# New weights for spreading the wide score maxima over the feed-forward stage of a four-block sequence kernel

### What is the reference?

```python
scores = jnp.einsum('bghnd,bhsd->bghns', q, k)
attn = jax.nn.softmax(scores / SCALE, axis=-1)
out = jnp.einsum('bghns,bhsd->bghnd', attn, v)
...
return out @ Wo + bo
```

```python
hidden = jnp.einsum('bsd,df->bsf', x, W1) + b1
imag = w_imag * jnp.sin(theta + hidden * 0.1)
quantum_phase = jnp.cos(theta) * w_real + jnp.sin(theta) * w_imag
q = hidden + quantum_phase * imag * 0.1
act = jax.nn.relu(q)
return jnp.einsum('bsf,fd->bsd', act, W2) + b2
```

### Which lines change?

The weights by which `merge` deals out the wide maxima are changed. The number of maxima, the other keys and their order stay the same.

```diff
-WEIGHT = {"h0": 1.0, "h": 1.0, "w20": 0.45, "w2p": 0.45, "w2": 0.45}
+WEIGHT = {"h0": 0.52, "h": 0.52, "w20": 0.82, "w2p": 0.82, "w2": 0.82}
```

### Where does the old version spend its time?

The page is one execution under the profiler, slowest core; times in us unless marked ns, Lnnn a source line. Parts: engine busy times, 40 slices in busy tenths (PEclk is TensorE's granted clock), DMA queues, the critical chain, the costliest instruction groups (busy, mean ns, idle before and its releaser), DMA issues.

```text
span 7152.3 us, 119708 instructions
## 1 busy us (share of the span) xinstructions
PE 6524.7 (91%) x35616; PEld 3576.5 (50%) x35616; DVE 4913.2 (69%) x9803; ACT 3699.8 (52%) x4903; POOL 1215.2 (17%) x1826
## 2 busy tenths in 40 slices
PE   6899998999999999998999999999899999999998
PEld 5355373553636436364463644536445373453734
DVE  4857668576675766757667576675767757677575
ACT  3453745547455474544636446464464644646456
POOL 1013021120201203012030120202202021120212
PEclk9899999999999999999999999999999999999999
DMA  1301111020110201102011030110201103011020
GB/s 45 49 7 34 26 34 26 8 45 17 30 26 8 45 17 31 25 8 50 13 31 26 8 54 9 30 26 8 54 8 30 26 10 52 8 31 29 15 44 7
DMA packets 144387, 187.41 MB, mean 26 GB/s; under 512 B 32736, under 2 KB 76768, under 8 KB 143712
## 3 DMA queue, kind: packets, MB, share of 16 engines
q1 hardware_dynamic: 143712, 179.00, 13.5%
HBM read 124.38 MB, written 50.33 MB: 24 GB/s over the span
## 4 chain that ended last, share of the span: by engine, by line
PE 47%; issue 30%; DVE 9%; POOL 9%; ACT 2%; SPq 1%; DVEq 1%; DMA 0%; POOLq 0%; ACTq 0%
PE banks L1176 14%; PE bank L1390 10%; PE bank L1358 7%; DVE neg L1087 5%; PE banks L1378 4%; POOL r L736 4%; PE bank L1176 3%; PE bank L1289 2%; POOL ln_s L720 2%; PE banks L1187 2%; PE bank L1287 1%; PE bank L1187 1%; POOL xs L725 1%; POOL xf L730 1%; POOL ln_s L718 1%
## 5 line engine op out<-in xcount | busy, mean ns | idle before, releaser
L856 ACT ACTIVATE r<-banks 128x1024 f32<-128x1024 f32 x2048 | 2006.4, 1024 | 595.5 <-PE banks L1378 594.0
L1087 DVE TENSOR_REDUCE neg<-bank 128x1 f32<-128x512 f32 x2560 | 1647.6, 686 | 482.1 <-PE bank L1358 479.1
L1390 PE MATMUL bank<-r,v_aug 128*32 128x512 f32 x8192 | 1105.2, 613 | 10.1 <-ACT r L856 10.1
L1079 DVE TENSOR_REDUCE neg<-bank 128x1 f32<-128x1024 f32 x768 | 921.1, 1221 | 241.1 <-PE bank L1358 229.5
L718 POOL TENSOR_TENSOR ln_s<-ln_s,cols 128x1 f32<-128x1 f32 x512 | 131.1, 256 | 3723.9 <-DVE ln_s L953 3723.9
L1409 PE MATMUL banks<-r_a,w_f 128*128 128x512 f32 x1024 | 620.7, 698 | 26.4 <-DVE r L1134 26.0
L1422 PE MATMUL banks<-w_f,r 128*128 128x256 f32 x2048 | 519.3, 394 | 25.4 <-DVE r L1134 22.9
L736 POOL TENSOR_TENSOR r<-r 128x512 f32<-128x512 f32 x256 | 325.8, 1273 | 743.6 <-DVE r L1125 743.6
L1422 PEld LDWEIGHTS banks<-w_f,r 128*128 128x128 f32 x2048 | 367.1, 190 | 140.2 <-issue 65.0
L712 POOL TENSOR_TENSOR r<-r 128x256 f32<-128x256 f32 x256 | 197.9, 773 | 1132.6 <-DVE r L1024 1132.6
L873 ACT ACTIVATE r<-banks,cols 128x512 f32<-128x512 f32 x256 | 174.8, 683 | 380.2 <-PE banks L1409 376.3
(11 more groups left out here) (171 smaller groups left out, 11378.9 us busy)
## 6 DMA issues: line engine op xcount, KB each, us to landing
q_scratch<-q_parts SPq DMA_DIRECT2D x64, 512.0 KB, 4.2
q_first<-q_scratch SPq DMA_DIRECT2D x192, 128.0 KB, 4.4
q_second<-q_scratch SPq DMA_DIRECT2D x192, 128.0 KB, 6.1
q_own<-q_scratch SPq DMA_DIRECT2D x192, 128.0 KB, 7.2
q_late<-q_scratch SPq DMA_DIRECT2D x192, 128.0 KB, 6.4
xs<-x SPq DMA_DIRECT2D x64, 256.0 KB, 2.8
out<-xf SPq DMA_DIRECT2D x32, 512.0 KB, 3.0
w_f<-W SPq DMA_DIRECT2D x2, 1024.0 KB, 8.5
```

The costliest lines, as they stand in the source:

```text
L856: a(probs[:, 4 * (c % 2) + h, :], ps03[:, lo:lo + 2, :].rearrange("p a n -> p (a n)"), ACT.Exp, scale=1.0 / HD ** 0.5).then_inc(S["p"], 1)
L1079: last = v.tensor_reduce(neg[:, u % 2, n:n + 1], ps47[:, lo:lo + 2, :].rearrange("p a n -> p (a n)"), AX.X, ALU.max, negate=True).then_inc ...
L1087: v.tensor_reduce(neg2[:, n, r:r + 1], src, AX.X, ALU.max, negate=True).then_inc(S["mx"], 1)
L1390: last = mm(bank[7][32 * h:32 * h + 32, :], v_aug[:, TT * r + c, u % KV, :], probs[:, 4 * (c % 2) + h, r * HALF:(r + 1) * HALF], start=(c ...
```

### What were the times without the change?

| what | value |
|---|---|
| time, median of 3 runs | 7152.54 us (7146.04 to 7164.33) |
| profiled execution: its own time / span | 7154.02 us / 7152.3 us |
| granted TensorE clock, mean | 0.973 |
| PE busy | 6524.7 us (91%) |
| DVE (VectorE) busy | 4913.2 us (69%) |
| ACT (ScalarE) busy | 3699.8 us (52%) |
| POOL (GpSimd) busy | 1215.2 us (17%) |
| wide maxima, VectorE, x768 | 921.1 us, mean 1221 ns |
| hidden products, TensorE, 1024 matmul instructions | 620.7 us, mean 698 ns |
| result products, TensorE, 2048 matmul instructions | 519.3 us, mean 394 ns |
| chain that ended last | PE 47%, issue 30%, DVE 9%, POOL 9%, ACT 2% |

### Did it help?

New time over old: 0.9865, so faster.

The kernel with the new weights takes 7057.05 us (median, 7053.62 to 7058.98) against 7150.7 us before in the same comparison: a ratio of 0.9865, 95% interval 0.9848 to 0.9882, 94 us less.

A forecast was written before the change was run, and what follows sets the result against it. VectorE and TensorE were taken to limit the stage in turns, part by part. Net 2 us less in each of 15 turns, 30 us, plus 20 us from the clock: 7152 - 50 = 7102 us; predicted 7100 us, range 7030 to 7160.

The forecast's parts named there:

- Maxima move out of the hidden part, and TensorE then sets its pace.: First part of the stage: maxima fall from 25 to 14, TensorE sets the pace, about 32.5 us, 9 less.
- TensorE's price of a maximum: Any part of the stage: one maximum costs TensorE 0.42 us, from its start to that of the next product.
- The last part becomes VectorE's and takes 31 us.: Last part, result products alone: maxima from 10 to 20, VectorE 31.5 us against TensorE's 28.6; about 31 us, 6.5 more.
- The middle part hardly changes.: Middle part of the stage: maxima from 15 to 17, VectorE 27.7 us, still under 29.4; about +0.5 us.
- The clock gives back 1 to 2 us a turn.: Hidden part: lowered clock cost 5.7 us in one of two turns read; 1 to 2 us a turn back, 20 us.
- The way to the slower side.: Last part: TensorE's short stops lower its clock, backlog delays scores; 3 us more a turn, about 7175 us; slower 0.14.

### Why was the prediction right in its direction and too small in its sum?

The main cause of the measured 94 us: in the part of the stage that holds hidden products, VectorE was busy for 36.8 of 41.5 us and TensorE for 36.2, so TensorE stood still 4.5 us a turn and, averaged over the 15 turns, ran at the lower clock for 11.0 us of the part. The new weights took 11 of 25 maxima out of that part, and it fell from 45.4 us on average to 30.2, with no stop but 0.47 us at its very end and without lowered clock in any of 15 turns. The last part paid 8.3 us of that back. What shows it: with VectorE's reductions cut to half their elements (nothing changed on TensorE) the old weights gave 6944 us and the new ones 6963, so with VectorE's load that much lighter the new order is worth nothing, even 19 us less than nothing.

**Maxima move out of the hidden part, and TensorE then sets its pace.** Right. The forecast was 32.5 us with one wait left; it is 30.2 us, with one wait of 0.47 us. The step that was mis-sized is TensorE's price of a maximum. The forecast took 0.42 us, from the start of its two products to that of the next one. In the timeline one half and one maximum take 1.48 us together, but two halves in a row and one maximum 2.35 us, so the second maximum costs 2 x 1.48 - 2.35, some 0.62 us: the product behind a maximum takes 1.06 us, and the one behind another product of its kind 0.86. With 0.62 the sum comes near: 41.5 - 11 x 0.62 - 4.5 of stops = 30.2 us, with nothing left for the wait of 0.47. It isn't exact: with VectorE's reductions cut to half their elements, so that it hardly holds TensorE up, the same 11 maxima are worth 34.8 - 29.5 = 5.3 us of TensorE's time, 0.49 each, as some of them stand directly behind another maximum there and cost less.

**The last part becomes VectorE's and takes 31 us.** The size was near (32.1 us at full clock), the reason was wrong, so the nearness is luck. VectorE was busy 30.2 us there, TensorE 30.4, and TensorE's rows run one behind the other: 24.9 + 9 x 0.62 = 30.5 us of its own, and three stops of 1.7 us together. The forecast had 28.6 us for TensorE, as it priced a maximum at 0.42. With the reductions halved and VectorE busy for only 20.4 us, the part still took 30.5 us. In turns at full clock the stops of the stage fell from 9.1 to 5.4 us, 3.7 less, and TensorE's other time grew by 0.5 us; that is the 3.2 us won at full clock.

**The middle part hardly changes.** Right: 29.6 to 29.9 us, forecast +0.5. Its stops (3.7 us a turn before and after) come mostly from the activation chain that gives a bank back. The new weights don't change them, but VectorE's load does: with its reductions halved they fell to 1.2 us.

**The clock gives back 1 to 2 us a turn.** This was the term that missed by most: 3.4 us a turn, 51 of the 98 us. Two turns were read and one had lowered clock; in all 15 turns 13 had it, 12.5 us of it a turn, and the whole stage paid 4.4 us for that. Afterwards 2.3 us a turn are left, all in the last part behind its stop of 0.85 us. That stops bring it was tested with a long one: VectorE made to repeat one maximum of the hidden part four times brought stops of 4.2 us a turn (one of 3.8), lowered clock there in 15 of 15 turns, and 7173 us, all the gain and more. For stops as short as those of the kernel before (at most 2.0 us) it rests on the order in the traces, the clock falling behind them, and on their going together. The Trainium skill, "TensorE: Matmul & The Clock Gate", section "A second HAM failure mode: psum-queue depth-cycling", tells of a kernel in which TensorE, cycling through PSUM banks, idles briefly between groups of matmuls often enough for its clock to go back and forth. This case agrees: stops of 0.2 to 2.0 us for a bank pair, and 12.5 us a turn at the lower level. The Trainium skill, same page, section "HAM oscillation — how this bites in real kernels", counts half of the throttled time as lost. By that, an estimate from its rule, 12.5 us would cost 6.2 us a turn; measured are 4.4 us. A slower TensorE also lets VectorE catch up: in turns with 17 us of lowered clock three stops, 3.8 us together, are left in the hidden part, in turns at full clock seven, 5.3 us together.

**The way to the slower side.** The forecast named lowered clock in the last part and a backlog behind it. The first part of that is real, in 7 of 15 turns, and costs 1.0 us a turn; the attention that follows did not get longer.

Not shown is why the clock fell in some turns and not in others behind the same stop: in the kernel before, the hidden part of every turn has the same first stop of 1.2 us and one of 2.0 us some twenty microseconds on. The clock fell behind the first in 6 of 15 turns, only behind the second in 7, and behind neither in 2.

### What carries over to other kernels?

When the work of a second engine is spread over a stage of the first, count for each part what both need and deal it out so that the second never needs more; an average over the stage hides that one part is short and the next has slack. Read the clock in every turn, not in one: stops cost their length and then, in many turns, the clock behind them, here half of what the spreading won (3.4 of 6.6 us a turn). And a balance of totals is not the end: with equal weights VectorE's total fitted each part, yet stops remained where its work bunched and where the transposes fell, and the kernel took 7080 to 7118 us against 7054 to 7059 with the new weights.

### What did the runs show of the hardware that was not expected?

- Two products on TensorE cost more when others stand between: a hidden half of 2 x 512 columns took 1.06 us behind a maximum's products and 0.86 us behind another half, at full clock in both cases.
- The sum of the stops doesn't set how much clock is lost: with stops of 4.5 us a turn in the hidden part, one of them 2.0 us, lowered clock there was 11.0 us a turn; with 5.1 us of stops, none over 1.34 us, it was 4.7 us. A single stop of 0.99 us in that part, with VectorE's reductions halved and the old weights, was followed by none in 15 turns, while three stops within 5.4 us, the last of 0.85, were followed by it in 7 of 15 (last part, new weights).
- With stops of 4.2 us a turn put into the hidden part, lowered clock in the rest of the turn, where nothing was changed, rose from 8.5 to 12.2 us a turn and that rest took 2 us longer. Why is not shown: the kernel before, with 4.5 us of shorter stops in that part, had 8.8 us there.
